# A four-layer transformer kernel on one core: mask product over 64 rows, weights and rows loaded at other times, queues in another order

## The diff under test

- The mask product goes over 64 rows: `onb` gets 128 partitions of ones, and of the 64 rows of `mb` under each head all but one are zero. DVE zeroes `mb` at the start of the joint stage, and SP waits for this before it loads the mask rows.
- `load_cross` is cut into three parts: keys and values; queries; output. The first has its own semaphore, and early keys wait for it alone.
- In the experts, the writes of x to `acc_rows`, the first `raw` load, the mask and the float8 weights move behind the loop that stores the early keys.
- After the last expert's products, SP loads layer 2's key, value and query weights within the expert stage; only the output weight is left for the joint stage.
- `scatter` waits for DVE's first half ahead of its first two transfers, and for the second ahead of the others; it waits for the preceding scatter before either.
- At the joint stage's start the first piece of x is loaded first; the small rows come last; the other pieces get later places.
- TIMES gets other values for nearly every entry, so steps change places in all five queues. In PE's list, layer 2's scores stand right behind layer 1's in 213 of 256 steps in both kernels.

```diff
-        self.onf, self.onb = sb("onf", [128, 128]), sb("onb", [65, 128], BF16)
+        self.onf, self.onb = sb("onf", [128, 128]), sb("onb", [128, 128], BF16)
...
-        load_cross(c, sp, 1)
+        for part in range(3):
+            load_cross(c, sp, 1, part)
...
         sp.wait_ge(sig("f_sct"), 32)
-        for i in range(4):
-            sp.e.dma_start(self.acc_v[:, 8 * i:8 * i + 8, :], c.x[:, 8 * i:8 * i + 8, :]).then_inc(sig("f_acc"), 16)
...
-        raw(0)
...
         for i, m in enumerate(EARLY1):
             sp.wait_ge(sig("f_kev"), i + 1)
             sp.e.dma_start(c.kv_d[0][i], self.KV[i % 4]).then_inc(sig(f"f_kes{i % 4}"), 16)
...
                 context(j)
+        for i in range(4):
+            sp.e.dma_start(self.acc_v[:, 8 * i:8 * i + 8, :], c.x[:, 8 * i:8 * i + 8, :]).then_inc(sig("f_acc"), 16)
...
+        raw(0)
...
         for e in range(2, 8):
...
         sp.wait_ge(sig("f_qw"), 48)
+        sp.wait_ge(sig("f_dnp"), 16)
+        load_cross(c, sp, 2, 0)
+        load_cross(c, sp, 2, 1)
...
         def scatter(e):
             ix = self.IX[e % 4][0]
-            g.wait_ge(sig("f_ys"), 2 * e + 2)
...
             for i in range(4):
+                g.wait_ge(sig("f_ys"), 2 * e + 1 + i // 2)
...
-            p.wait_ge(c.sig("w1"), 64)
+            p.wait_ge(c.sig("w1k"), 32)
...
+    dsts = cross_weights(c, layer)
+    for i in ((1, 2), (0,), (3,))[part]:
+        sp.e.dma_start(dsts[i], srcs[i].rearrange("(k p) n -> p k n", p=128)
+                       ).then_inc(c.sig(f"w{layer}" + ("k" if part == 0 else "")), 16)
...
+            sp.wait_ge(sig("zero"), 1)
             for row in (0, 64):
                 sp.e.dma_start(self.mb[row:row + 1, :],
...
+        if first:
+            v.e.memset(self.mb.bitcast(F32), 0.0).then_inc(sig("zero"), 1)
...
-                    i = mm(out[:, h, 0:256], c.onb[64 * h:64 * h + 1, :], self.mb[64 * h:64 * h + 1, 256 * b:256 * b + 256],
+                    i = mm(out[:, h, 0:256], c.onb[64 * h:64 * h + 64, :],
+                           self.mb[64 * h:64 * h + 64, 256 * b:256 * b + 256],
                            start=False, stop=True)
...
-    "pe": {"late": -6, "c1.turn_x": -2.196, "c1.qk": -1.753, "c1.scores": -0.062, "c1.turn": 4.033,
-           "c1.values": 4.255, "c1.pv": 5.829, "c1.project": 6.925,
+    "pe": {"late": -6, "c1.turn_x": -3.107, "c1.qk": -1.643, "c1.scores": 0.089, "c1.turn": 4.286,
+           "c1.values": 4.352, "c1.pv": 5.872, "c1.project": 6.31,
...
-    "sp": {"weights": -14.632, "late": -6, "reload": 0, "c1.fetch": -9.736, "c1.load_k": 1.707, "c1.load_v": 5.74,
-           "c2.fetch": -3.975, "c2.load_k": -0.396, "c2.early_fetch": 0.4, "c2.early": 0.5, "c2.load_v": 4.252},
+    "sp": {"weights": -21.867, "late": -6, "reload": 0, "c1.fetch": -4.754, "c1.load_k": -1.072, "c1.load_v": 4.175,
+           "c2.early": -1.354, "c2.fetch": -1.2, "c2.load_k": -0.627, "c2.early_fetch": -0.546, "c2.load_v": 4.918},
...
-        steps.update({"late": [((0,), 2)], "weights": [((0,), 0)], "reload": [((i,), t) for i, t in enumerate((-20, -13, -12, -11))]})
+        steps.update({"late": [((0,), 2)], "weights": [((0,), 0)], "reload": [((i,), t) for i, t in ((1, -13), (2, -1), (3, 8))]})
...
+        reload(0)
+        self.f2.sync_begin(sp)
         self.a1.sync_small(sp)
-        self.f2.sync_begin(sp)
-        walk(self.order["sp"], {**self.a1.sync(sp), **self.a2.sync(sp), "reload": reload, "weights": lambda _: load_cross(c, sp, 2),
+        walk(self.order["sp"], {**self.a1.sync(sp), **self.a2.sync(sp), "reload": reload, "weights": lambda _: load_cross(c, sp, 2, 2),
```

More of the change, by code:

```diff
@@ L644, in sync @@
         sp.wait_ge(sig("f_sct"), 32)
+        for i, m in enumerate(EARLY1):
+            sp.wait_ge(sig("f_kev"), i + 1)
+            sp.e.dma_start(c.kv_d[0][i], self.KV[i % 4]).then_inc(sig(f"f_kes{i % 4}"), 16)
+            j = self.early_b.index(m // 8) + 2
+            if m // 8 not in [k // 8 for k in EARLY1[i + 1:]] and j < len(self.early_b):
+                sp.wait_ge(sig("f_kep"), i + 1)
+                context(j)
         for i in range(4):
@@ L656, in sync @@
                        a["w8T"].bitcast(U8).rearrange("(k p) n -> p k n", p=128)).then_inc(sig("f_mk"), 16)
[L657 to L663, removed]
         for e in range(2, 8):
@@ L1152, in vector, with load_cross @@
                 v.wait_ge(sig("f_qd"), e - 3)
-def load_cross(c, sp, layer):
+def load_cross(c, sp, layer, part):
     a = c.a
@@ L1161, in load_cross @@
         srcs = (a["L2_Wq"], a["L2_Wkv"][:, 0:1024], a["L2_Wkv"][:, 1024:2048], a["L2_Wout"])
-    for dst, src in zip(cross_weights(c, layer), srcs):
-        sp.e.dma_start(dst, src.rearrange("(k p) n -> p k n", p=128)).then_inc(c.sig(f"w{layer}"), 16)
+    dsts = cross_weights(c, layer)
+    for i in ((1, 2), (0,), (3,))[part]:
+        sp.e.dma_start(dsts[i], srcs[i].rearrange("(k p) n -> p k n", p=128)
+                       ).then_inc(c.sig(f"w{layer}" + ("k" if part == 0 else "")), 16)
 def cross_weights(c, layer):
@@ L1608, in qk @@
             bank, cx = enter((P, "qk", 8 * b + g)), self.CX[b % 2]
-            t.wait_ge(c.sig(f"w{self.layer}"), 64)
+            t.wait_ge(c.sig(f"w{self.layer}k"), 32)
+            t.wait_ge(c.sig(f"w{self.layer}"), 32)
             t.wait_ge(sig("xT"), b + 1)
```

## What the kernel has to compute

```
x = x + L0_xattn(norm(x), ctx, ctx)             # 16 heads of 16, causal
x = x + L0_ffn(norm(x))                         # 8 experts, each takes its 512 best rows

# layer 1 attention: 16 heads of 64, rank 32
scores = (q * inv_temp) . k / 8
scores = where(mem_mask, scores, -inf)          # one mask row per batch, the same for all queries
full   = softmax(scores);  keep = scores >= 32nd largest of the row
sparse = full * keep / (sum(full * keep) + 1e-8)
x = x + (sparse . v) @ Wo
x = x + L1_ffn(norm(x))                         # weights rounded to -1, 0, 1; activations to 8 bits

x = x + L2_xattn(norm(x), ctx)                  # 16 heads of 64, plain softmax
x = x + L2_ffn(norm(x))                         # float8
x = x + L3_xattn(...); x = x + L3_ffn(...)      # untouched by the change
```

## Where the time went without the edit

| | |
|---|---|
| median of 3 runs | 3395.2 us (3391.97 to 3395.51) |
| the profiled execution | 3399.79 us, of which the span from the first to the last instruction is 3398.1 us |
| PE, DVE, ACT, POOL busy | 3058.9 us (90%), 2562.1 us (75%), 2341.5 us (69%), 2119.9 us (62%) |
| chain of waits, by engine | DVE 30%, PE 24%, ACT 15%, POOL 7%, issue 7%, DMA 2%, POOLq 0% |
| layer 0's experts | from 421.5 us (SP's first load) to 750.0 us |
| joint stage | from 750.0 us to about 2860 us |

### Its profile

The page is one execution under the profiler, slowest core; times in us unless marked ns, Lnnn a source line. Parts: engine busy times, 40 slices in busy tenths (PEclk is TensorE's granted clock), DMA queues, the critical chain, the costliest instruction groups (busy, mean ns, idle before and its releaser), DMA issues.

```text
span 3398.1 us, 63456 instructions
## 1 busy us (share of the span) xinstructions
PE 3058.9 (90%) x19239; PEld 2162.9 (64%) x19271; DVE 2562.1 (75%) x9485; ACT 2341.5 (69%) x7209; POOL 2119.9 (62%) x3576
## 2 busy tenths in 40 slices
PE   8999977968978999999989999999999897997984
PEld 5666655536756776676666666666667554774873
DVE  5666645537999999999999999999999854552334
ACT  6777621106989999989989999989989873331111
POOL 5666502434877887888888888788788752015125
PEclk9999988988999999999999999999999998996997
DMA  3310152543100000000000000000000011002787
GB/s 126 110 62 29 53 186 80 135 119 122 54 26 1 4 11 12 4 12 12 4 21 12 6 12 17 15 6 11 8 19 11 25 44 47 22 15 98 237 261 250
DMA packets 145179, 195.60 MB, mean 58 GB/s; under 512 B 13219, under 2 KB 119228, under 8 KB 144700
## 3 DMA queue, kind: packets, MB, share of 16 engines
q1 hardware_dynamic: 132422, 166.35, 15.2%
q0 software_dynamic: 12288, 25.18, 2.8%
q10 hardware_dynamic: 128, 0.00, 0.0%
HBM read 127.38 MB, written 62.53 MB: 56 GB/s over the span
## 4 chain that ended last, share of the span: by engine, by line
DVE 30%; PE 24%; ACT 15%; POOL 7%; issue 7%; DMA 2%; another core or an unknown queue 1%; SPq 1%; POOLq 0%; ACTq 0%; DVEq 0%
DVE s_W L1446 5%; DVE s_W L1450 4%; DVE s_W L1432 3%; DVE s_W L1463 3%; DVE s_W L1428 2%; DVE s_W L1437 2%; PE ps L1672 2%; PE ps L1648 2%; ACT s_W L1564 2%; ACT s_W L1546 2%; POOL s_W L1369 2%; PE ps L2775 2%; PE ps L2764 2%; POOL s_W L228 2%; ACT s_W L1538 2%
## 5 line engine op out<-in xcount | busy, mean ns | idle before, releaser
L1369 POOL TENSOR_SCALAR s_W<-s_W 128x256 f32<-128x256 f32 x512 | 590.6, 1154 | 70.4 <-ACT s_W L1538 22.2
L1446 DVE MATCH_REPLACE8 s_W<-s_W 128x256 f32<-128x256 f32 x1024 | 410.0, 407 | 0.0
L1648 PE MATMUL ps<-s_W 64*128 64x256 f32 x2048 | 360.8, 428 | 37.2 <-ACT s_W L1511 19.3
L1373 POOL TENSOR_TENSOR s_W<-s_W 128x256 f32<-128x256 f32 x512 | 373.8, 751 | 20.5
L1450 DVE MAX8 s_W<-s_W 128x8 f32<-128x256 f32 x1024 | 379.6, 411 | 0.0
L1660 PE MATMUL ps<-s_idf,s_W 128*128 128x128 f32 x2048 | 329.5, 284 | 21.5 <-ACT s_W L1555 20.1
L1660 PEld LDWEIGHTS ps<-s_idf,s_W 128*128 128x128 f32 x2048 | 226.0, 141 | 164.4 <-issue 120.9
L1572 ACT ACTIVATE s_W<-ps 128x512 f32<-128x512 f32 x512 | 320.3, 626 | 4.7 <-PE ps L1660 2.6
L1564 ACT ACTIVATE s_W<-ps,s_W 128x256 f32<-128x256 f32 x512 | 242.3, 490 | 110.2 <-DVE s_W L1463 109.6
L1546 ACT ACTIVATE s_W<-s_W 128x256 f32<-128x256 f32 x512 | 263.9, 535 | 56.4 <-POOL s_W L1373 50.9
L363 POOL TENSOR_SCALAR s_W<-s_W 128x128 f32<-128x128 f32 (+1 forms) x512 | 210.0, 429 | 123.4 <-DVE s_W L400 122.1
(11 more groups left out here) (397 smaller groups left out, 7975.7 us busy)
## 6 DMA issues: line engine op xcount, KB each, us to landing
s_W<-in_ctxT SPq DMA_DIRECT2D x82, 256.0 KB, 2.8
s_RA<-in_L_expert SPq DMA_DIRECT2D x36, 514.0 KB
s_W<-keys_values SPq DMA_DIRECT2D x114, 128.0 KB, 2.1
s_RC<-in_L_expert SPq DMA_DIRECT2D x18, 514.0 KB
keys_values<-s_W SPq DMA_DIRECT2D x33, 256.0 KB, 2.0
s_RC<-expert_in SPq DMA_DIRECT2D x31, 256.0 KB
keys_values<-s_RC SPq DMA_DIRECT2D x24, 256.0 KB, 2.0
expert_in<-s_W SPq DMA_DIRECT2D x4, 1280.0 KB, 6.3
```

What stands on the lines that cost most here:

```text
L1369: at.append(g.did(g.e.tensor_scalar(cm[:, h, :], sc[:, h, :], sm[:, 48 + 8 * h + 7:48 + 8 * h + 8], NEG, ALU.is_lt, ALU.mult)))
L1373: g.e.tensor_tensor(cm[:, h, :], cm[:, h, :], sc[:, h, :], ALU.add).then_inc(sig("cut"), 1)
L1446: cut_at.append(v.did(v.e.match_replace(out=cut[:, h, :], in_to_replace=m8[rnd][h], in_values=cut[:, h, :], imm_value=-3e38)))
L1648: i = mm(out[:, h, 0:256], q[64 * h:64 * h + 64, :], k[64 * h:64 * h + 64, :], start=True, stop=not first)
```

## Timing with the edit

Run time went down by 1.4%.

The changed kernel takes 3347.95 us in the median of 4 runs (3343.63 to 3349.94), against 3395.36 for the kernel before beside it: a ratio of 0.9861, 95% interval 0.9844 to 0.9878, or 47 us (41 to 53) less. Run again later beside others it gave 0.9845 (0.983 to 0.986). 3336 (3303 to 3368) was forecast. The time is near; the path to it is only in part the one forecast, as the experiments show.

The account below looks back on a forecast made before the run. DVE was taken as the floor, with PE often late for it in the joint stage. Early terms of 31.2 us plus 28 made 59.2 off 3399.8, or 3340.6; less 4.6 to the median, 3336 (3303 to 3368).

Parts of the forecast that it names:

- The mask: Joint stage of layers 1 and 2: a 64-row product saves PE 4.3 us a batch, 1.8 reaching the end; 28 us (12 to 48).
- The first rival: Joint stage: mask product gives nothing, waits being paced by the loop through ACT and POOL; 3364 us; chance 0.20.
- I cost that at 0: Joint stage: queues permuted with the same distance in steps between producer and consumer, forecast to cost or gain 0 us.
- The third rival: Joint stage: the new step order lengthens each batch, ACT's turn delaying layer 2's exponentials; 45 us lost, 3409 us; chance 0.05.
- The second: Rival, joint stage: DVE's floor is reached at 99% busy, so 62 us go in place of 28; 3302 us; chance 0.12.
- The stall: Layer 0's experts: PE's 13.88 us wait for a context before an early key product goes.
- The first gather: Layer 0's experts: it lands among the moved writes, costing 1.5 us (0 to 4.2), or 2.8 by the queue-turn rule.
- Gather waits: Experts: five of PE's six waits for gathered rows go as scatters and gathers move up; 3.8 us (0 to 3.8).
- scatter in halves: End of the experts: two scatters issued after the first half of the products, so the last goes out 3.4 us earlier.
- The weights beside the scatter: End of the experts: three weights (3 MB) loading beside the last scatter cost up to 4.2 us; net stage-end gain taken as 2.0.
- the forecast's own signs of being wrong: Batch staying at 123.5 us, first gather 5 us late, barrier later than 20 us ahead of 750, or ACT awaiting early-key stores.
- Start of the joint stage: PE's 13.05 us wait for layer 2's first context goes, weights being already loaded; 13.0 us (9 to 13).

## Looking back

### Why the prediction was near, and where it failed

*The mask, 28 us (1.8 a batch): failed.* "Time taken out of PE helps there, down to DVE's floor." The first half of the mechanism was right (gap gone, 0.65 us in place of the 0.55 forecast) and PE lost 3.1 us of work a batch (4.3 forecast), but alone that gave nothing: PE's waits for ACT grew by 3.0. The wait table named PE as the last releaser, and I took PE's load for the cause; the line to read next was PE's own wait for ACT. The first rival was right on this, on the kernel before, and in the new order too a batch without a fall of the clock gains only 0.2 us.

*"I cost that at 0": failed.* The joint stage became 23.2 us shorter. By the ratio 13 are the order's alone, and about 10 more come once the mask goes with it. A batch goes from 123.5 to 121.4, with 1.4 given back where the clock falls. The third rival saw that the order might decide and had the sign wrong. The second had its floor nearly right: DVE is busy 98% of a batch without a fall. That the forecast of the stage is near is luck: two errors of the same size met, 28 for the mask and 0 for the order, against 23 for both.

*The stall, 13.9: held.* 72.4 and 71.7 us in place of 86.8 and some 88.8: 14 to 17.

*The first gather, priced 1.5, at the worst 4.2: cost 4.8*, shown by moving the writes. Another queue was no protection. The Trainium skill, "DMA: Bandwidth & Descriptors", Queues, rings and completion order, has the engines take queues in turn; the estimate of 2.8 us made with it was too small as well, and no row here shows the turns themselves.

*Gather waits 3.8 and scatter in halves 3.4: both came* (five waits gone; the last issue 2.9 us sooner behind the last sums). *The weights beside the scatter, up to 4.2: cost 6.6*, outside the bounds again. PE also was 2.9 us longer busy from gather to drain (186.97 against 184.12, clock 0.92 against 0.94). So this stretch grew by 9 to 11 us, where 4.3 less was forecast. With it one of the forecast's own signs of being wrong came true: the barrier comes at 739.4 us (743.9 in the second profile), 10.6 ahead of 750 and not 20.

*Start of the joint stage, 13.0: 16 to 18* (39.6 to 40.8 became 22.4 to 24.0). Some 6 to 7 of it are the weights' early issue (29.9 without it), which the drain had paid for.

Sum over the profiles: the three stretches together fall from 338.1 to 343.0 us in the kernels with the loads of before to 315.4 and 318.6, 20 to 28 in place of 31.2. By the ratio, order and mask against the changed kernel run beside it, the loads and scatters are worth 0.88% (0.68 to 1.08), 30 us. With 23 for the joint stage the profiles make 43 to 51, beside 47 and 53 by the ratios.

### What to carry to other kernels

A wait says who came last, not why: before work is taken off an engine, read what that engine itself waits for, because in a closed loop of queues its saved time turns into another wait. Orders written by hand for several engines are one object; a permutation is never free by default (-13 us for the new order, +127 and +102 for two lists that took only some of its times). To test a part of such an order, compare the lists step by step: times taken over alone can make exchanges that neither order has. A transfer moved off one path lands beside another: price gathers, scatters and small rows at the new place.

### What had not been expected of the hardware

A wait of PE of 1.5 us is in some batches followed by 3.7 us at a granted clock near 0.5 and in others not, with the same instructions. A scatter with accumulation, 3.8 us from last issue to landing alone, took 10.8 beside 3 MB of loads in another queue.
